# One weight transfer per channel, weights of the last rows 12 channels ahead, and patches in ten pieces from two queues

### What is the reference?

```python
x = x + _L0_conv_ref(_gn(x), ...)      # attention
x = x + _L1_conv_ref(_gn(x), ...)      # below
...
out = _bn(_dwconv(x, w_large, kl // 2), ...) + _bn(_dwconv(x, w_small, ks // 2), ...) + _bn(x, ...)
```

### Which lines change?

The scratch of the Toeplitz weights gets a second copy for the upper half of the partitions, shifted by the four rows that were left out, so that one transfer of 256 KB brings a channel's weights to all 128 partitions at full width (before: 128 KB and 96 KB). The copies are written twice: most rows in the first stage, the centre row just ahead of the convolution, half of it from ScalarE's queue. The late weights have a buffer of 16 channels in place of 8 and are asked for 12 channels ahead. The patches of a group come in five pieces for each half, the lower half from SyncE's queue, the upper from ScalarE's, in between the channels.

```diff
-            for b in range(CB):
-                sp.dma_start(toep_dram[b * P:(b + 1) * P, :, (TOP + mid) * RUN:(TOP + mid + 1) * RUN],
-                             row[:, b].rearrange("p i x u a -> p i (x u a)")).then_inc(sent, 16)
+            send(sp, 0)
...
+            act.wait_ge(made, len(jobs))
+            send(act, 1)
...
-    def load_group(sp, g, par):
-
-        for h in range(2):
-            v = patch_dram[h * HALF_ROWS:h * HALF_ROWS + 1, bass.ds(g, 1), :, :].rearrange("p a i n -> p (a i n)")
...
+    NPART = 5
+    TPP = TI // NPART
+
+    def load_part(eng, g, par, h, k):
+
+        v = patch_dram[h * HALF_ROWS:h * HALF_ROWS + 1, bass.ds(g, 1), k * TPP:(k + 1) * TPP, :].rearrange("p a i n -> p (a i n)")
+        eng.dma_start(raw[h * HP:(h + 1) * HP, par, k * TPP:(k + 1) * TPP].rearrange("p i c j -> p (i c j)"),
+                      bass.AP(v.tensor, v.offset, [[TH * PITCH, TW], [PITCH, HALF_ROWS], [1, TPP * GRP * TJ]])).then_inc(raw_in[par], 16)
...
-        late = sb("late", [P, NTOEP, ERUN], F16)
+        late = sb("late", [P, GRP, ERUN], F16)
...
+            PART_AT = (2, 5, 8, 10, 13)
+            LATE_AT = {NTOEP + 3: (1, 0), NTOEP + 7: (1, 1), 3: (0, 2), 7: (0, 3)}
...
-                v = toep_dram[bass.ds(ch, 1), :, :].rearrange("a i n -> (a i) n")
-                for h, skip in ((0, SKIP * RUN), (1, 0)):
-                    sp.dma_start(toep[h * HP:(h + 1) * HP, c % NTOEP, skip:KRUN],
-                                 bass.AP(v.tensor, v.offset, [[JR * RUN, TW], [RUN, HALF_ROWS], [1, KRUN - skip]])).then_inc(
-                                     toep_in[c % NTOEP], 16)
+                v = toep_dram[bass.ds(ch, 1)].rearrange("a h i n -> (a h i) n")
+                sp.dma_start(toep[:, c % NTOEP, :],
+                             bass.AP(v.tensor, v.offset, [[JR * RUN, 2 * TW], [RUN, HALF_ROWS], [1, KRUN]])).then_inc(
+                                 toep_in[c % NTOEP], 16)
...
-                    if c == GRP // 2 and (inner or g + 2 < NG):
-                        address(sp, (g + 2) * (TI * GRP * TJ))
-                        sp.wait_ge(edge_done, g * NPC + NPC)
-                        start.load_group(sp, g + 2, par)
+                    if c in PART_AT and (inner or g + 2 < NG):
+                        k = PART_AT.index(c)
+                        address(sp, (g + 2) * (TI * GRP * TJ) + k * (TI // start.NPART * GRP * TJ))
+                        if k == 0:
+                            sp.wait_ge(edge_done, g * NPC + NPC)
+                        start.load_part(sp, g + 2, par, 0, k)
...
-                        if c % CPP == CPP - 1 and not (at(g, 0) and c < NTOEP):
-                            load_late(g, c // CPP)
+                        if c in LATE_AT:
+                            ahead, q = LATE_AT[c]
+                            if (inner or g + ahead < NG) and not (at(g, 0) and ahead == 0):
+                                load_late(g + ahead, q)
...
         def _(act):
             STORE_AT = (7, 10, 13)
...
+            PART_AT = (1, 3, 6, 9, 14)
...
+                    if c in PART_AT and (inner or g + 2 < NG):
+                        k = PART_AT.index(c)
+                        address(act, (g + 2) * (TI * GRP * TJ) + k * (TI // start.NPART * GRP * TJ))
+                        if k == 0:
+                            act.wait_ge(edge_done, g * NPC + NPC)
+                        start.load_part(act, g + 2, par, 1, k)
```

More of the change, by code:

```diff
@@ L70 @@
 KRUN = NS * TH * RUN
[L71 to L74, removed]
+TOP = (TH - 1, HALF_ROWS - 1)
+JR = TOP[0] + KL
 ETAPS = KL - (TH + 1)
@@ L375, in stage_qkv @@
         band = sb("band", [P, CB, KL, TW, NU, 2], F16)
-        blank = sb("blank", [P, TOP * RUN], F16)
+        blank = sb("blank", [P, TOP[0] * RUN], F16)
         late = sb("late", [P, CB, NU, EROWS, TW, 2], F16)
@@ L452, in _ @@
             for b in range(CB):
-                for lo in (0, TOP + KL):
-                    sp.dma_start(toep_dram[b * P:(b + 1) * P, :, lo * RUN:(lo + TOP) * RUN],
-                                 blank[:, :].unsqueeze(1).broadcast_to([P, TW, TOP * RUN])).then_inc(blank_out, 16)
+                for h, lo, n in ((0, 0, TOP[0]), (1, 0, TOP[1]), (1, TOP[1] + KL, JR - TOP[1] - KL)):
+                    sp.dma_start(toep_dram[b * P:(b + 1) * P, h, :, lo * RUN:(lo + n) * RUN],
+                                 blank[:, 0:n * RUN].unsqueeze(1).broadcast_to([P, TW, n * RUN])).then_inc(blank_out, 16)
             def step(t, par, inner=False):
@@ L497, in _ @@
                 sp.wait_ge(v_out[i], 16 * UNITS)
-            sp.wait_ge(blank_out, 16 * 2 * CB)
+            sp.wait_ge(blank_out, 16 * 3 * CB)
         @block.scalar
@@ L530, in bands @@
                     act.wait_ge(band_made, ix * (2 * CB) + n + 1)
-                    act.dma_start(toep_dram[b * P:(b + 1) * P, bass.ds(ix, 1), TOP * RUN:(TOP + KL) * RUN]
-                                  .rearrange("p a n -> p (a n)"),
-                                  band[:, b].rearrange("p j x u a -> p (j x u a)")).then_inc(band_out[b], 16)
+                    v = toep_dram[b * P:(b + 1) * P, 0, bass.ds(ix, 1), TOP[0] * RUN:JR * RUN].rearrange("p a n -> p (a n)")
+                    act.dma_start(bass.AP(v.tensor, v.offset, [[2 * TW * JR * RUN, P], [TW * JR * RUN - (TOP[0] - TOP[1]) * RUN, 2],
+                                                               [1, KL * RUN]]),
+                                  band[:, b].rearrange("p j x u a -> p (j x u a)").unsqueeze(1)
+                                  .broadcast_to([P, 2, KL * RUN])).then_inc(band_out[b], 16)
             def first_tap(u, par, o):
@@ L1231, in make, with send @@
                     copy(row[:, b, :, :, u, part], window).then_inc(made, 1)
+        def send(eng, h):
+            for b in range(CB):
+                eng.dma_start(toep_dram[b * P:(b + 1) * P, h, :, (TOP[h] + mid) * RUN:(TOP[h] + mid + 1) * RUN],
+                              row[:, b].rearrange("p i x u a -> p i (x u a)")).then_inc(sent, 16)
         @block.sync
@@ L1241, in _ @@
                          allow_slow_non_contiguous=True).then_inc(cst_out, 16)
-            sp.wait_ge(sent, 16 * CB)
+            sp.wait_ge(sent, 16 * 2 * CB)
             sp.wait_ge(cst_out, 16)
@@ L1296, in depthwise_start @@
     PITCH = NG * TI * GRP * TJ
-    def load_group(sp, g, par):
-        for h in range(2):
-            v = patch_dram[h * HALF_ROWS:h * HALF_ROWS + 1, bass.ds(g, 1), :, :].rearrange("p a i n -> p (a i n)")
-            sp.dma_start(raw[h * HP:(h + 1) * HP, par].rearrange("p i c j -> p (i c j)"),
-                         bass.AP(v.tensor, v.offset, [[TH * PITCH, TW], [PITCH, HALF_ROWS], [1, TI * GRP * TJ]])).then_inc(raw_in[par], 16)
+    NPART = 5
[4 more added lines that the diff above has]
+                      bass.AP(v.tensor, v.offset, [[TH * PITCH, TW], [PITCH, HALF_ROWS], [1, TPP * GRP * TJ]])).then_inc(raw_in[par], 16)
     def first_load(sp):
-        load_group(sp, 0, 0)
+        for k in range(NPART):
+            for h in range(2):
+                load_part(sp, 0, 0, h, k)
     def masks(gp):
@@ L1323, in masks @@
                         base=HP + HALF_ROWS - 1, channel_multiplier=-1).then_inc(masked, 1)
-        G.memset(toep[0:HP, :, 0:SKIP * RUN], 0.0).then_inc(masked, 1)
     start = Shared()
@@ L1328, in depthwise_start @@
     start.raw_in, start.masked, start.NTOEP = raw_in, masked, NTOEP
-    start.load_group, start.first_load, start.masks = load_group, first_load, masks
+    start.load_part, start.first_load, start.masks, start.NPART = load_part, first_load, masks, NPART
     return start
@@ L1337, in stage_depthwise @@
     CPP = GRP // NPC
-    NQUAD = NTOEP // CPP
     NCB = 4
@@ L1368, in stage_depthwise @@
         toep_in = [sem(f"toep_in{i}") for i in range(NTOEP)]
-        late_in = [sem(f"late_in{i}") for i in range(NQUAD)]
+        late_in = [sem(f"late_in{i}") for i in range(NPC)]
         side_ready = sem("side_ready")
@@ L1419, in load_late @@
                 address(sp, first * (P * ERUN), 2)
-                sp.dma_start(late[:, q % NQUAD * CPP:(q % NQUAD + 1) * CPP, :],
-                             edge_dram[bass.ds(first, CPP)].rearrange("c u x y n -> (u x y) c n")).then_inc(
-                                 late_in[q % NQUAD], 16)
+                sp.dma_start(late[:, part_of(q), :],
+                             edge_dram[bass.ds(first, CPP)].rearrange("c u x y n -> (u x y) c n")).then_inc(late_in[q], 16)
             def step(g, par, inner=False):
@@ L1426, in step @@
                     if at(g, 0) and c == 2:
-                        start.load_group(sp, 1, 1)
-                    if c == GRP // 2 and (inner or g + 2 < NG):
-                        address(sp, (g + 2) * (TI * GRP * TJ))
-                        sp.wait_ge(edge_done, g * NPC + NPC)
-                        start.load_group(sp, g + 2, par)
+                        for k in range(start.NPART):
+                            start.load_part(sp, 1, 1, 0, k)
```

(25 more changed lines are left out.)

### Where does the old version spend its time?

The page is one execution under the profiler, slowest core; times in us unless marked ns, Lnnn a source line. Parts: engine busy times, 40 slices in busy tenths (PEclk is TensorE's granted clock), DMA queues, the critical chain, the costliest instruction groups (busy, mean ns, idle before and its releaser), DMA issues. The chain is left out here.

```text
span 3101.5 us, 51004 instructions
## 1 busy us (share of the span) xinstructions
PE 2722.0 (88%) x17273; PEld 1829.4 (59%) x17273; DVE 2523.7 (81%) x3512; ACT 1482.6 (48%) x1921; POOL 77.2 (2%) x144
## 2 busy tenths in 40 slices
PE   0069999999999999999959999749989998989998
PEld 0036666666666666666645666536666676666766
DVE  7959999999999999999978999766566666667664
ACT  0044445445455555543326777635444554445543
POOL 0010000000000000000000000000000000000000
PEclk9999999999999999999979999869999999999999
DMA  9951122232222222210039999888788888888885
GB/s 339 416 176 42 57 66 73 74 91 65 76 89 70 79 81 80 85 55 11 6 117 339 348 345 350 266 173 208 193 206 220 221 203 214 209 218 223 207 212 164
DMA packets 336728, 517.09 MB, mean 167 GB/s; under 512 B 149440, under 2 KB 266944, under 8 KB 333504
## 3 DMA queue, kind: packets, MB, share of 16 engines
q1 hardware_dynamic: 319296, 448.26, 49.1%
q10 hardware_dynamic: 17280, 66.85, 7.5%
HBM read 351.88 MB, written 163.14 MB: 166 GB/s over the span
## 5 line engine op out<-in xcount | busy, mean ns | idle before, releaser
L782 PE MATMUL qk_qb<-qk_xhi,whi 128*128 128x384 f16 x2592 | 846.3, 327 | 19.5 <-DVE qk_xlo L678 14.3
L782 PE MATMUL qk_qb<-qk_xlo,whi 128*128 128x384 f16 x2592 | 846.2, 326 | 0.0
L782 PE MATMUL qk_qb<-qk_xhi,wlo 128*128 128x384 f16 x2592 | 846.2, 326 | 0.0
L699 DVE SCALAR_TENSOR_TENSOR qk_dw<-qk_pool,qk_wd,qk_dw 128x768 f32<-128x768 f32 (+2 forms) x864 | 837.0, 1009 | 0.1
L1619 PE MATMUL cv_cb<-cv_hi,cv_toep 128*128 128x288 f16 x1536 | 364.3, 297 | 117.7 <-DMA cv_late<-toeplitz_edge_scratch 87.9
L686 DVE TENSOR_REDUCE qk_pool<-qk_qb 128x192 f32<-128x768 f32 x432 | 411.9, 954 | 67.1 <-PE qk_qb L782 50.1
L1486 ACT ACTIVATE cv_res<-cv_cb,cv_cst 128x288 f32<-128x288 f32 x384 | 190.1, 501 | 517.7 <-PE cv_cb L1625 468.8
L1536 DVE TENSOR_TENSOR cv_lo<-cv_norm,cv_hi 128x1300 f16<-128x1300 f32 x96 | 145.5, 1515 | 291.2 <-ACT cv_hi L1458 291.2
L1625 PE MATMUL cv_cb<-cv_hi_next,cv_toep 128*128 128x288 f16 x1536 | 367.5, 300 | 0.0
L782 PEld LDWEIGHTS qk_qb<-qk_xhi,whi 128*128 128x128 f16 x2592 | 254.0, 98 | 182.7 <-DVE qk_xlo L678 16.1
L782 PEld LDWEIGHTS qk_qb<-qk_xhi,wlo 128*128 128x128 f16 x2592 | 253.9, 98 | 168.3 <-issue 1.0
(11 more groups left out here) (164 smaller groups left out, 3495.4 us busy)
## 6 DMA issues: line engine op xcount, KB each, us to landing
patch_scratch<-pr_turned SPq DMA_DIRECT2D x75, 832.0 KB, 9.4
cv_raw<-patch_scratch SPq DMA_DIRECT2D x48, 1300.0 KB, 12.1
st_x<-in_x SPq DMA_DIRECT2D x24, 2304.0 KB, 17.1
qk_xf<-in_x SPq DMA_DIRECT2D x72, 768.0 KB, 4.2
pr_xb<-in_x SPq DMA_DIRECT2D x24, 2304.0 KB, 9.9
out<-cv_rows ACTq DMA_DIRECT2D x72, 768.0 KB, 5.5
cv_toep<-toeplitz_scratch SPq DMA_DIRECT2D x384, 128.0 KB, 5.6
cv_toep<-toeplitz_scratch SPq DMA_DIRECT2D x384, 96.0 KB, 4.2
```

What stands on the lines that cost most here:

```text
L699: V.scalar_tensor_tensor(acc, pool[:, o, r + y:r + y + n, x:x + PW], wd[:, o, k:k + 1], acc, ALU.mult, ALU.add).then_inc(taps_done, 1)
L782: ins = nc.tensor.matmul(qbank[s % NQB][:, h, 0:2 * W], w[:, b, o * P:(o + 1) * P], x[:, par, j // 2, b, at_row:at_row + 2 * W], start=n = ...
```

### How fast was the old version?

| before | value |
|---|---|
| median of 3 runs | 3112.62 us |
| profiled execution | 3103.42 us, span 3101.5 us |
| PE busy | 2722.0 us (88%) |
| DVE busy | 2523.7 us (81%) |
| ACT busy | 1482.6 us (48%) |
| moved by DMA | 517.09 MB, mean 167 GB/s |
| queue of SyncE (q1) | 448.26 MB, 49.1% of 16 engines' span |
| queue of ScalarE (q10) | 66.85 MB, 7.5% |
| weights, late weights and patches, issue to landing (median) | 4.2 and 5.6 us a half, 6.2 us, 12.1 us |

### What happened to the run time?

Faster: a run takes 3.1% less time than it did.

The change made the kernel faster: 3010.13 us (median, 3007.22 to 3011.64) against 3106.75 us for the kernel before, ratio 0.9687 with a 95% interval of 0.9659 to 0.9716. The profiled execution after took 3008.74 us, its span 3007.0 us, so 94.5 us less than the span of before (3101.5 us).

What follows compares the result with a forecast made beforehand. TensorE was taken to set the convolution's time, with transfers nearly level once its wait for late weights went. From 3112.6 us, 84 us less for 22 groups and 3 us more at the start gave about 3030 us, range 2985 to 3080.

Steps and rivals of the forecast that it cites:

- the wait would vanish: Convolution stage: TensorE's wait for the last rows' weights, 22 waits, 87.9 us, 4.0 us each, was expected to go.
- The price put on it: Per group: 4.0 us wait plus 2.2 us slow channel; without them TensorE would need 37.1 us instead of 43.3.
- a group would take 39.5 us: Convolution group: transfers at 38.4 us nearly level with TensorE, imperfect overlap allowed for; 22 x 3.8 = 84 us less.
- 2.0 us for 32 KB more a channel: DMA in a convolution group: 0.52 MB more adds 2.0 us to 36.4 us busy, giving 38.4 us.
- the start would cost 3 us: Before the convolution stage: writing the centre row of the weights twice, in the open, costs about 3 us.
- the doubled writes in the first stage would cost nothing: First stage: the doubled writes meet an idle DMA and cost nothing.
- The way in which it might have ended slower: Group end: last piece lands late, TensorE's fourth fill waits 7.5 us; 46.8 us a group, about 3190 us; slower 0.08.

### Why was the prediction right, and where its sum was off?

**The main cause.** Before the change the weights of the last rows were asked for about four channels ahead in SyncE's queue, which had just been given 2.6 MB of patches; they landed some 12 us later, and in each group of 16 channels TensorE stood still for 4.0 us (87.9 us in 22 waits) and then ran about a channel at its lower clock (granted 0.51 of full speed). Both had to come together, the block in front and the short lead, and the change ends each of them: the longer lead alone took the kernel from 3108.52 to 2994.07 us, the patches in pieces from two queues alone to 3022.15 us, full-width weights alone to 3106.28 us, which is no difference. In the whole change the lead can be taken back and the time stays (3012.61 us beside 3010.13 us). Whether it is the cutting or the second queue that helps in the pieces is not shown. The Trainium skill, "DMA: Bandwidth & Descriptors", section "Queues, rings and completion order", says that on each DMA engine a queue's descriptors are consumed in order, while an engine takes turns between queues; the traces agree with the first: the longest landing of these weights (128 KB a transfer), between 2140 and 2960 us, was 14.7 us behind the block of patches before, still 14.6 us with the longer lead alone, and 6.0 us with the pieces alone.

**That the wait would vanish: right.** None of the 22 waits is left. The price put on it was right too: the prediction took 4.0 us of waiting and about 2.2 us of slow clock off a group of 43.3 us and left 37.1 us for TensorE, and the run with the last piece of patches two channels earlier, in which TensorE was busy for 700.00 of 700 us, took 37.29 us a group.

**That a group would take 39.5 us because transfers and TensorE were nearly level: wrong in its reason, and 0.9 us too much.** This is the step that failed. The prediction took a DMA share of 0.84 as time used up (36.4 us of a group) and added 2.0 us for 32 KB more a channel. But with the same transfers and the last piece of patches issued after channel 12 instead of 14, a group took 37.29 us with a DMA share of 0.90 at 260 GB/s, 33.6 us by the same reading, less than the 36.4 us before with fewer bytes. Nor did the 32 KB more a channel cost the 2.0 us: with full-width weights alone the share was 0.80 in place of 0.84 and a group stayed at 43.25 us, so 34.6 us in place of 36.4, though more bytes were moved. The share is no reserve that fills up with the bytes. The Trainium skill, "Perfetto Trace Analysis", section "Identifying the Most-Contended Engine", calls occupancy misleading for DMA because there are 16 engines; these runs agree that it misleads, and do not test the reason. What set the group after the change was a circle through the last piece of patches: ScalarE issues it behind a store that waits for VectorE's last copies of the results, it lands some 6 us later, VectorE starts to normalise late, and TensorE waits 1.07 us (22.5 us in 21 waits) for a copy back, which in turn delays the next store. The group came to 38.58 us, 1.3 us over TensorE's own time; by 22 groups the prediction's 39.5 us was 20 us too slow.

**That the start would cost 3 us: too little.** It cost 10.8 us up to the third channel: 4.2 us for the centre row written twice, and most of the rest because the first piece of patches for group 2 stands ahead of the third channel's weights, and SyncE waits there until group 0 is normalised. Runs with one part of the change each agree: from the centre row's first write to the third channel it was 29.4 us before, 33.8 us with full-width weights alone, 37.4 us with the pieces alone and 40.5 us after the change. The prediction had not read the new order of the queue in the first group. That the doubled writes in the first stage would cost nothing fits: the centre row's first write came at 2036.52 us after and at 2036.78 us before.

**The sum.** From the 3030 us predicted, 20 us less for the groups, 8 us more for the start, and 6 us less because the kernel before took 3106.75 us in this comparison instead of 3112.62 us: 3012 us, beside 3010.13 us measured. The range of 2985 to 3080 us held it, but two errors of opposite sign are in the 20 us by which its centre missed, so that nearness is in part luck.

**The way in which it might have ended slower: the mechanism was there, its size was not.** The prediction's rival was that the last piece comes late and holds up VectorE, and through it TensorE's fourth fill (TensorE transposes the results of the group before in nine fills, and the fourth has to wait until VectorE has copied back the first). Exactly that fill waits now. But the piece landed in about 6 us, not in 12.4 us, and the wait was 1.1 us, not 7.5 us; after it TensorE's granted clock stayed at 1.00. Issued two channels earlier the piece cost TensorE no wait, and the kernel took 2982.38 us, some 26 us below the change ((0.9687 - 0.9603) by 3107 us).

### What carries over to other kernels?

When a small transfer is late, look at what its queue was given just before it: either a longer lead for the small one or a finer cut of the large one may be enough. With both, the second may bring nothing, as the longer lead did here, or a new wait, as the pieces did. When a large load is cut and its pieces are strung along another engine's program, place the last piece by what that engine waits for ahead of it, not only by the time that is left until its use. And read the first round of a loop by itself, since a wait that is met long before in the steady state can stand ahead of everything at the start.

### What did the runs show of the hardware that was not expected?

- More bytes did not take more DMA time. With whole patches and the longer lead, the share of DMA was 0.94 at 243 GB/s with 224 KB a channel in two transfers, and 0.91 at 259 GB/s with 256 KB in one; without the longer lead it was 0.84 at 213 GB/s and 0.80 at 225 GB/s, each from 2200 to 2900 us. Why the wider transfer takes less of it no run shows. The rows of the four in this order:

```profile
2200.00:2900.00 700.00, 688.21 (x5072) 523.77 (x5071) 520.49 (x973) 388.61 (x513) 0.00 (x0) 1.00 0.94 243
2200.00:2900.00 700.00, 694.04 (x5117) 528.57 (x5118) 525.10 (x981) 394.63 (x520) 0.00 (x0) 1.00 0.91 259
2200.00:2900.00 700.00, 637.16 (x4470) 472.17 (x4468) 460.14 (x858) 344.18 (x454) 0.00 (x0) 0.94 0.84 213
2200.00:2900.00 700.00, 635.29 (x4475) 471.87 (x4473) 461.44 (x861) 344.30 (x455) 0.00 (x0) 0.94 0.80 225
```

- Waits of 0.7 us in most groups (the longer lead alone, the first of these rows) and of 1.1 us (the whole change, from 2400 to 2600 us) left TensorE's granted clock at 1.00. The waits of 4.0 us before were followed by six matmuls in 1.62 us instead of 0.74 us: the clock granted behind the wait that ended at 2521.02 us was 0.51, that is 1.2 in place of 2.4 GHz (us, busy us of each engine, then PEclk, DMA share, GB/s):

```profile
2521.00:2526.50 5.50, 5.48 (x23) 3.38 (x24) 4.39 (x10) 1.28 (x2) 0.00 (x0) 0.51 0.78 241
```
